# Reordering the first two tiles of a gate/up stage: products ahead of the adapter products, an activation ahead of three splits

### What is the reference?

```python
def lora_add(base, inp, A, B):
    Ab = A[layer_idx][lora_indices]
    Bb = B[layer_idx][lora_indices]
    t = jnp.einsum('bri,bni->bnr', Ab, inp)
    return base + jnp.einsum('bor,bnr->bno', Bb, t) * SCALE
gate = lora_add(jnp.einsum('bnh,fh->bnf', x, W_gate), x, A_gate, B_gate)
up = lora_add(jnp.einsum('bnh,fh->bnf', x, W_up), x, A_up, B_up)
act = jax.nn.silu(gate) * up
down = lora_add(jnp.einsum('bnf,hf->bnh', act, W_down), act, A_down, B_down)
...
x = x + _L0_cond_ref(...)   # this MLP
x = x + _L1_cond_ref(...)   # a linear layer with routed adapters
x = x + _L2_cond_ref(...)   # attention over a paged cache
x = x + _L3_cond_ref(...)   # a linear layer, its weights chosen by batch row
```

### What does the change do?

On TensorE, the products of both halves of tile 1 stand ahead of the adapter products of tiles 0 and 1; before, those of the second half stood between the two. On ScalarE and VectorE the activation of tile 0 stands directly behind the split of w_up for tile 2, then come the split of b_up for tile 2, the activation of tile 1, and last the splits of the router's weights and of a_down. No operation is added or taken away.

```diff
@@ ScalarE
             split_w_up(2, 0)
+            activate(0, 0)
+            split_b_up(2, 0)
+            activate(1, 1)
             act.wait_ge(s_small, 16 * SMALL)
             copy(router[:, :, 0:E], router_in[:])
             for t in range(2):
                 ins = copy(rows_of(a_down[:, :, t, own(t)]), a_dn_rows(t))
             ins.then_inc(s_ah, 1)
-            split_b_up(2, 0)
-            activate(0, 0)
-            activate(1, 1)
             with act.Fori(1, NF // 2) as j:
@@ TensorE
                         pe.wait_ge(s_traw, w + 1)
                     for c in range(C):
                         up(1, 1, t, w, c)
+            for t in range(2):
                 pe.wait_ge(s_bl, t + 1)
                 for half in range(2):
                     pe.wait_ge(s_th, 2 * half + 2)
                     pe.wait_ge(s_tl, half + 1)
                     for w in range(2):
                         up_lora(t, t, half, w)
```

### Where does the old version spend its time?

The page is one execution under the profiler, slowest core; times in us unless marked ns, Lnnn a source line. Parts: engine busy times, 40 slices in busy tenths (PEclk is TensorE's granted clock), DMA queues, the critical chain, the costliest instruction groups (busy, mean ns, idle before and its releaser), DMA issues.

```text
span 1341.1 us, 23874 instructions
## 1 busy us (share of the span) xinstructions
PE 1315.8 (98%) x7240; PEld 1139.3 (85%) x7240; DVE 997.1 (74%) x2232; ACT 772.3 (58%) x1561; POOL 913.4 (68%) x1097
## 2 busy tenths in 40 slices
PE   8999999989999999999999999999999999999998
PEld 6888877868888888888888888888888888888886
DVE  4544431767888888888788878888888888887876
ACT  4644310356675666666656666666666666665564
POOL 0333143568887778877877887788778777877762
PEclk9899999999999999999999999999999999999999
DMA  8665675335566555655565556556565655554545
GB/s 196 219 223 204 212 252 177 102 117 160 166 167 175 152 151 152 195 160 156 155 186 163 152 161 168 167 162 168 168 164 153 183 146 164 153 148 142 145 158 188
DMA packets 266216, 225.62 MB, mean 168 GB/s; under 512 B 149254, under 2 KB 226183, under 8 KB 262919
## 3 DMA queue, kind: packets, MB, share of 16 engines
q1 hardware_dynamic: 262024, 190.91, 49.8%
q0 software_dynamic: 4096, 33.56, 7.3%
HBM read 185.07 MB, written 72.89 MB: 192 GB/s over the span
## 4 chain that ended last, share of the span: by engine, by line
PE 85%; DVE 7%; issue 3%; DMA 2%; POOL 2%; ACT 2%; SPq 1%; DVEq 0%; POOLq 0%; ACTq 0%
PE ps L1308 25%; PE ps L1310 25%; PE ps L1309 25%; PE ps L1584 5%; PE ps L1494 2%; POOL prob L688 1%; DVE prob_turned L1192 1%; PE ps L1330 1%; ACT prob L909 1%; DVE prob L1234 1%; DVE w_lo L962 1%; DMA prob_rows<-prob_turned 1%; PE ps L1500 0%; DMA pT_lo<-prob_rows 0%; PE ps L1407 0%
## 5 line engine op out<-in xcount | busy, mean ns | idle before, releaser
L1234 DVE CUSTOM_DVE_ANT_0 prob<-ps,row_mask,neg_scale 128x640 f32<-128x640 f32 x256 | 223.7, 882 | 57.6 <-PE ps L1310 51.8
L909 ACT ACTIVATE prob<-prob,neg_max 128x640 f32<-128x640 f32 x256 | 212.4, 830 | 74.3 <-DVE neg_max L1234 74.0
L688 POOL TENSOR_SCALAR prob<-prob,row_inv 128x640 f32<-128x640 f32 x256 | 202.7, 806 | 41.5 <-DVE row_inv L1242 37.9
L655 POOL TENSOR_TENSOR pT_lo<-pT_lo,pT_hi 128x1024 fp32r<-128x1024 f32 x63 | 152.2, 2416 | 80.3 <-ACT pT_hi L709 80.3
L592 POOL DMA_DIRECT2D kv_rows<-in_kv x128 | 62.7, 490 | 153.1 <-issue 108.4
L1308 PE MATMUL ps<-kT_hi,qT_hi 128*128 128x320 f32 x512 | 159.0, 311 | 2.8 <-DVE kT_lo L962 2.1
L1309 PE MATMUL ps<-kT_lo,qT_hi 128*128 128x320 f32 x512 | 158.2, 309 | 0.0
L1310 PE MATMUL ps<-kT_hi,qT_lo 128*128 128x320 f32 x512 | 157.9, 308 | 0.0
L1308 PE MATMUL ps<-pT_hi,v_hi 128*128 128x512 f32 x320 | 131.9, 412 | 0.0
L709 ACT ACTIVATE qT_hi<-ps 128x512 fp32r<-128x512 f32 x64 | 38.4, 600 | 159.0 <-PE ps L1494 159.0
L1310 PE MATMUL ps<-pT_hi,v_lo 128*128 128x512 f32 x320 | 126.5, 395 | 0.0
(11 more groups left out here) (248 smaller groups left out, 3779.4 us busy)
## 6 DMA issues: line engine op xcount, KB each, us to landing
kv_rows<-in_kv POOLq DMA_DIRECT2D x128, 256.0 KB, 4.5
prob_rows<-prob_turned SPq DMA_DIRECT2D x63, 512.0 KB, 2.6
pT_lo<-prob_rows SPq DMA_DIRECT2D x252, 128.0 KB, 2.8
k_in<-kv_rows SPq DMA_DIRECT2D x256, 64.0 KB, 3.1
v_in<-kv_rows SPq DMA_DIRECT2D x64, 256.0 KB, 3.6
wq_in<-in_wq SPq DMA_DIRECT2D x32, 384.0 KB, 4.3
row_mask<-mask_rows SPq DMA_DIRECT2D x64, 160.0 KB, 3.7
w_in<-in_w SPq DMA_DIRECT2D x9, 1024.0 KB, 6.1
```

Source lines behind the costliest of these rows:

```text
L655: gp.tensor_tensor(late(pTl), f32(late(pTl)), f32(late(pTh)), ALU.subtract).then_inc(s_ll, 1)
L688: gp.tensor_scalar(prob[:, h, :], prob[:, h, :], row_inv[:, h:h + 1], 1.0, ALU.mult, ALU.mult).then_inc(s_pn, 1)
L909: act.activation(prob[:, h, :], prob[:, h, :], ACT.Exp, bias=neg_max[:, h:h + 1], scale=-1.0, accum_out=row_sum[:, h:h + 1]).then_inc(s_e, 1)
L1234: dve.tensor_tensor_reduce(out=prob[:, h, :].rearrange("p (k n) -> p k n", k=2), in0=ps[:, bank:bank + 2, 0:KHALF], in1=row_mask[u][:].rea ...
```

### How long did it take before?

| | us |
|---|---|
| measured time, median of 3 runs | 1340.57 (1339.44 to 1341.64) |
| the profiled execution's own time | 1342.77 |
| span of the profiled execution | 1341.1 |
| TensorE busy, of the span | 1315.8 (98%) |
| ScalarE busy | 772.3 (58%) |
| VectorE busy | 997.1 (74%) |
| share of the chain that ended last: PE, DVE | 85%, 7% |
| start of the last product before the first adapter product | 31.12 |
| start to start of the products just before it | 0.23 |
| start of tile 1's adapter products | 44.41 |
| start of tile 2's products | 45.36 |
| start of tile 2's first and last adapter products | 48.11 and 57.07 |

### Did it help?

New time over old: 0.9981, so close to no change.

The changed kernel takes 1338.14 us (median of 21 runs) against 1340.78 for the kernel before (21 runs): ratio 0.9981, 95% interval 0.9975 to 0.9987, that is 2.5 us faster (1.7 to 3.4, the interval times 1340.78). One of the 21 runs of the changed kernel took 3359.46 us; it counts as slow and stays out of the ratio and its interval. The profiled execution took 1339.20 us, its span is 1337.5, and TensorE is busy for 1314.1 of it (98%).

A forecast was written before the change was run, and what follows sets the result against it. TensorE was taken to set the time in this stretch: -6.5 us for the gap and slow clock, +1.25 and +1.85 for two new waits, sum -3.4 us, giving 1337.2 us, range 1335.5 to 1340.3.

The forecast's parts named there:

- What the old gap cost: TensorE before tile 0's adapter products: 3.51 us idle, then 3.0 us lost at clock 0.50; both go, 6.5 us.
- The first new wait: TensorE ahead of tile 2, needing the buffer tile 0's activation frees at 39.95: idle 1.25 us.
- The second new wait: TensorE twelve products into tile 2, at 42.7, needing b_up 2, split behind the activation, at 44.55: idle 1.85 us.
- That neither new wait would lower the clock: Tile 2: a fall behind either wait given a third together; 1340.2 us if behind the second, 1338.3 if behind the first.
- That both parts are needed: Not stated outright: products fill TensorE's gap, but tile 2 needs the buffer tile 0's activation frees; no separate size.
- That what is won reaches the end: From this stage to the kernel's end: the chain of waits runs through TensorE, so the sum of -3.4 us should arrive.

### Why was the prediction right, and where it was off?

The main cause: TensorE stood idle for 3.51 us ahead of tile 0's adapter products, waiting for their operand b_up 0, whose low part VectorE makes, and ran the next six microseconds at half clock. The change puts 24 products that need no b_up into that gap, and has tile 0 activated early enough for tile 2. In the traces the part from b_up 0 to the end of tile 2 takes 18.57, 18.58 and 18.58 us instead of 22.10, 3.5 us less; the whole kernel is 2.5 us faster (1.7 to 3.4).

**What the old gap cost: right.** The prediction priced it at 3.5 us of waiting and 3.0 us of slow clock. With 15 unused products put into the gap of the old kernel and nothing else changed, the adapter products of tile 0 started no sooner, yet from there to those of tile 1 it took 6.50 us instead of 9.39, at clock 1.00 instead of 0.50. So the clock's part is 2.9 us, and the idle gap is what lowers it. The Trainium skill (TensorE: Matmul & The Clock Gate, Part 1: The HAM clock gate) says that the slow clock is the default and that activity releases it; the trace agrees: 0.50, the lower of its two levels (1.2 GHz of 2.4), behind the idle 3.51 us, 1.00 when the gap is full.

**The first new wait, ahead of tile 2, which needs the banks that tile 0's activation frees: right.** The prediction had 3.15 us from the start of tile 0's adapter products to tile 2 (36.8 to 39.95); the trace has 3.15 (37.39 to 40.54). Of this it called 1.25 idle and the profile 1.08, because the row of the 16 adapter products lasts 2.08 us where the prediction put 1.9 (twice 0.95). The table load of 1.28 us stands in that wait: it starts only when the gate's adapter products are there, and the activation starts 1.30 us behind it. The Trainium skill (ScalarE: Activation LUTs, What ACT_TABLE_LOAD costs) gives about 1.28 us for the load, which the trace bears out, and about 2.66 us for a whole switch with the drain; here it took 1.30 us from the start of the load to the activation, and the measured figure decides.

**The second new wait, within tile 2 for its own operand b_up 2: right.** Predicted were 4.60 us from tile 2's first product to its first adapter product, of which 1.85 idle; the trace has 4.55 and 1.53, as the twelve products last 3.02 us there and not 2.75. The chain is the predicted one: copies of the activation, ScalarE's split of b_up 2 (2.12), VectorE's (1.22).

**That neither new wait would lower the clock: right, and it was the open point.** The prediction gave a fall behind either of them a third. The clock is 1.00 through both, with waits of 1.1 and 1.5 us. Behind longer waits at the same place it did fall: with b_up 2 split ahead of tile 0's activation one wait of 3.91 us was followed by five microseconds at 0.66 on average, and with the products moved alone one of 4.32 us by 0.50. These two kernels were no faster than the old one (1340.34 and 1341.16 us against 1340.41).

**That both parts are needed: implied, and shown.** Moving the products alone gives 1.0003 of the old time (0.9994 to 1.0012), because the gap only moves to tile 2, where it is 4.32 us long. Moving the activation alone gives 0.9999 (0.9990 to 1.0008), because nothing waits for it then.

**That what is won reaches the end: off in size.** The prediction let the whole of its sum, -3.4 us, reach the end, because TensorE sets the time in this stage. The traces have -3.5 where the change acts, and the time moved by 2.5 (1.7 to 3.4). So the step that failed, by the middle of the measured interval, is the one from the stage to the end. The interval comes within 0.1 us of the forecast, so the times alone do not tell whether a whole microsecond is missing. By its middle the gain is 0.19% (0.13% to 0.25%): it falls on the line between "faster", to which the prediction gave 0.55, and "within 0.2%", to which it gave 0.41.

Two things were seen in the traces to take from the gain. First, in the three traces of the changed kernel b_up 0 was ready 0.6, 0.5 and 0.3 us later than in the one of the old kernel. The delay is there long before the first moved instruction: ScalarE's copy of x that waits for a transfer at about 14 us starts at 14.47, 14.34 and 14.16 us, where it was 13.86. With it taken off, the 3.5 us stand undiminished in the lead at 275 us: 2.9, 3.0 and 3.2. Across all traces the moment of b_up 0 lies between 34.75 and 35.59; it is later in each of the five with tile 1's products moved forward (35.09 and more) than in each of the three without (35.02 and less). Whether the move causes it, and how, is not shown. Second, in one of the three the clock fell at the entry into the attention, the products of an output projection stood 0.43 us apart instead of 0.23, and 1.4 us of the lead were lost there; in the other two the lead was kept. That the changed kernel always gives that back is thereby out.

When that projection is first added to the accumulator the three leads are 1.5, 3.0 and 3.3 us, 2.6 on average, close to the measured 2.5. With one trace of the old kernel this is a hint and no proof, and how much of the 1.0 us missing is due to either stays open. Further on the traces cannot be set against the times: the old kernel's trace is from a run of 1342.77 us, 2.0 above its median.

### What carries over to other kernels?

In these traces a wait of TensorE costs its length and, where the clock falls behind it, up to nearly as much again: 2.9 us behind the wait of 3.5, 2.5 behind one of 4.3, 1.7 behind one of 3.9. Here breaking one long wait into two short ones was a gain although 1.1 and 1.5 us of waiting stayed. When work is pulled into a gap, ask what the consumer then waits for next: here the products alone only moved the gap by one tile, until the activation moved too. And what is won in one stage is to be read against how much the times differ from run to run, since a gain of 3.5 us in the trace came out as 2.5 give or take 0.8.

### What was not expected of the hardware?

Fifteen products whose results are not used, put into the gap, made the old kernel 2.1 us faster (0.9 to 3.4), only by keeping the clock up: the adapter products behind them started no sooner. And at the entry into the attention, where TensorE waits about 0.4, 2.1 and 2.1 us within ten microseconds in the old kernel, its one trace shows 1.00 throughout and three of the changed one show 0.86, 0.86 and 0.93 on average between 275 and 300 us, with no difference in the program there. The other four kernels run have the same program there too: the one with b_up 2 split first shows 0.93, and those with the products moved alone, the activation moved alone and the gap filled show 1.00. So the fall stands in all four traces in which both the products and the activation were moved, and in none of the other four; why is not shown. In one of the four it met the output projection and cost 1.4 us; in the other two of the changed kernel the lead was kept.
